# Second attention of a two-layer block: the row maxima handed back in two halves, one per batch element

### What is the reference?

```python
def _L1_xattn_ref(q, k, v):
    HEADS = 16
    MASKED_BIAS = -10000.0
    ...
    scores = jnp.einsum('bhqd,bhkd->bhqk', qh, kh) / math.sqrt(hd)
    qi = jnp.arange(Sq)[:, None] + (Sk - Sq)
    ki = jnp.arange(Sk)[None, :]
    causal = ki <= qi
    scores = jnp.where(causal[None, None], scores, jnp.asarray(MASKED_BIAS, scores.dtype))
    attn = jax.nn.softmax(scores, axis=-1)
    out = jnp.einsum('bhqk,bhkd->bhqd', attn, vh)
...
x = x + jnp.tanh(g_xattn[0]) * _L0_xattn_ref(_layernorm(x, axis=-1), ctx_2048, ...)
x = x + jnp.tanh(g_ffn[0]) * _L0_ffn_ref(_layernorm(x, axis=-1), ...)
x = x + jnp.tanh(g_xattn[1]) * _L1_xattn_ref(_layernorm(x, axis=-1), ctx_2048, ctx_2048)
x = x + jnp.tanh(g_ffn[1]) * _L1_ffn_ref(_layernorm(x, axis=-1), ...)
```

### Which lines change?

The chain of the maxima is made per batch element: `maxg`, `neg_g`, `parts_m`, `rows_m` and `masked_p` are laid out with the batch element before the heads, unit `m` becomes `m0` (after `r3`) and `m1` (after `r7`), and each is sent by a transfer of its own with a semaphore of its own. `s0` and `s1` wait for the first half, `s2` and `s3` for the second. The orders of the turns are rewritten. The 16 copies of value tiles go from GpSimd to ScalarE, the exponentials of the masked weights are done per batch element, the weights of the last part are loaded at turn 5 instead of turn 1, and turned in turns 6 and 7 only. The queue reads the stacks of a turn without waiting for the maxima first, and sends both halves after them. GpSimd's order in a turn is now: `split_unit`, `add_heads`, `low_values`, `rstd_pair`, first half of the maxima, `add_heads`, `low_values`, second half.

```diff
-        TURN_LEAD = "d0 r0 r1 e d1 r2 r3 d2 r4 r5 r6 r7 d3 m b2 t2".split()
-        TURN_0 = "s0 r0 r1 s1 r2 r3 q v0 b3 t3 r4 r5 s2 r6 r7 v1 l b4 m t4 s3 v2 o v3".split()
-        TURN_1 = "s0 q r0 r1 l- r2 r3 s1 r4 r5 v0 r6 r7 s2 v1 o- l b m t s3 v2 o v3".split()
-        TURN_4 = "s0 q r0 r1 l- r2 r3 s1 r4 r5 v0 r6 r7 s2 v1 o- l m s3 w0 v2 o v3".split()
-        TURN_5 = "s0 q r0 r1 l- r2 r3 s1 r4 r5 v0 r6 r7 s2 v1 o- l m s3 w3 v2 o v3".split()
-        TURN_6 = "s0 r0 r1 l- r2 r3 s1 r4 r5 v0 r6 r7 s2 v1 o- l w1 m s3 w4 v2 o v3".split()
-        TURN_7 = "s0 l- w2 o- s1 w5 v0 x0 s2 x1 v1 l w6 s3 w7 v2 w8 o v3 l+".split()
+        TURN_LEAD = "d0 r0 r1 e d1 r2 r3 d2 r4 r5 r6 m0 r7 d3 b2 m1 t2".split()
+        TURN_0 = "s0 r0 r1 s1 v0 r2 r3 q v1 s2 b3 m0 t3 r4 r5 s3 l r6 r7 v2 o b4 m1 t4 v3".split()
+        TURN_1 = "s0 q s1 r0 r1 v0 l- r2 r3 v1 o- s2 m0 r4 r5 s3 l r6 r7 v2 b o m1 t v3".split()
+        TURN_4 = "s0 q s1 r0 r1 v0 l- r2 r3 v1 o- s2 m0 r4 r5 s3 l r6 r7 v2 o m1 v3".split()
+        TURN_6 = "s0 s1 r0 r1 v0 l- r2 r3 v1 o- s2 m0 r4 r5 s3 l w0 r6 r7 v2 w3 o m1 w1 v3".split()
+        TURN_7 = "s0 l- w4 s1 v0 o- w2 x0 v1 s2 x1 l w5 s3 w6 v2 o w7 w8 v3 l+".split()
...
+            def send_maxima(g, b):
+                sp.wait_ge(g_used, ring_number(g, ("max", b)) + 1)
+                sp.dma_start(Qg[(g + 1) % 3][MAXROW:MAXROW + 3, :, b, :], rows_m[:, b, :]).then_inc(gmax_rows[b], 16)
             for g in TURNS1:
                 n = g + 2
-                if g == 0:
+                if g == -1:
+                    send_maxima(g, 0)
+                    read_stack(1, Qg, g_scratch, 0, GROUPS + 1)
+                    send_maxima(g, 1)
                     sp.wait_ge(down_done, PERIODS * STEPS)
                 if g >= 0 and n < GROUPS:
-                    sp.wait_ge(gmax_rows, 16 * (g + 1))
...
-                if 0 <= g + 1 < GROUPS:
-                    sp.wait_ge(g_used, ring_number(g, ("max",)) + 1)
-                    sp.dma_start(Qg[(g + 1) % 3][MAXROW:MAXROW + 3].rearrange("t h b s -> t (h b) s"), rows_m[:]).then_inc(gmax_rows, 16)
-                if g == 1:
+                if 0 <= g and g + 1 < GROUPS:
+                    send_maxima(g, 0)
+                    send_maxima(g, 1)
+                if g == 5:
...
+            def split_maxima(g, b):
...
+                pool.wait_ge(g_used, ring_number(g, ("row", b, 3)) + 1)
+                chain(nc.gpsimd.tensor_scalar(neg_g[:, b], maxg[:, b], floor[:, 0:1], -1.0, ALU.max, ALU.mult))
+                nc.gpsimd.tensor_scalar(masked_p[:, n % 3, b], neg_g[:, b], MASKED * 4.0, 0.0, ALU.add, ALU.min).then_inc(masked_in, 1)
+                chain(nc.gpsimd.tensor_copy(parts_m[:, b, 0], neg_g[:, b]))
+                chain(nc.gpsimd.tensor_tensor(res_m[:, b], neg_g[:, b], parts_m[:, b, 0], ALU.subtract))
+                chain(nc.gpsimd.tensor_copy(parts_m[:, b, 1], res_m[:, b]))
+                nc.gpsimd.tensor_tensor(parts_m[:, b, 2], res_m[:, b], parts_m[:, b, 1], ALU.subtract).then_inc(gmax_split, 1)
...
...
+            value_tile(0)
             for g in range(GROUPS):
-                act.wait_ge(masked_in, g + 1)
-                nc.scalar.activation(masked_p[:, g % 3], masked_p[:, g % 3], ACT.Exp, scale=0.25).then_inc(masked_ready, 1)
+                masked_weight(PER_GROUP * g)
...
+                    if cc == 0:
+                        value_tile(PER_GROUP * g + 1)
...
+                    if cc == 1:
+                        masked_weight(PER_GROUP * g + 1)
...
-                    if cc == 2:
+                    if cc == 1:
                         copy_out(PER_GROUP * g)
-                    if cc == (3 if g == 0 else 2) and g + 3 < GROUPS:
+                    if cc == (3 if g == 0 else 1) and g + 3 < GROUPS:
                         turn_queries(g + 3)
+                    if cc == 3 and g + 1 < GROUPS:
+                        value_tile(PER_GROUP * (g + 1))
...
-                        pe.wait_ge(gmax_rows, 16 * (g + 1))
+                        pe.wait_ge(gmax_rows[b], 16 * (g + 1))
```

More of the change, by code:

```diff
@@ L259, in program @@
         XF_lo = late_sb("XF_lo", [128, 2, 2, BLK], FP32R)
-        out_g = late_sb("out_g", [128, 2, 512], FP32)
+        maxg = late_sb("maxg", [128, PER_GROUP, L1_HEADS], FP32)
         num_g = late_sb("num_g", [128, 2, L1_HEADS, L1_HD], FP32)
@@ L265, in program @@
         rden_g = late_sb("rden_g", [128, 2, L1_HEADS], FP32)
-        maxg = late_sb("maxg", [128, L1_HEADS, PER_GROUP], FP32)
+        neg_g = late_sb("neg_g", [128, PER_GROUP, L1_HEADS], FP32)
+        res_m = late_sb("res_m", [128, PER_GROUP, L1_HEADS], FP32)
+        parts_m = late_sb("parts_m", [128, PER_GROUP, 3, L1_HEADS], BF16)
+        rows_m = late_sb("rows_m", [3 * L1_HEADS, PER_GROUP, 128], BF16)
+        masked_p = late_sb("masked_p", [128, 3, PER_GROUP, L1_HEADS], FP32)
+        between = late_sb("between", [128, 416], FP32)
         C1 = late_sb("C1", [128, B, D], FP32)
+        out_g = late_sb("out_g", [128, 2, 512], FP32)
         phase = ctx.enter_context(ExitStack())
@@ L271, in program @@
             Kg.append(tmp(f"Kg{i}", [STACK + 3, L1_HEADS, PER_GROUP, S], BF16))
[L272 to L276, removed]
         probs_g = tmp("probs_g", [128, 2, 8, S])
@@ L325, in program @@
         kq_step = sem("kq_step"); kq_split = sem("kq_split"); kq_stored = sem("kq_stored"); kg_ones = sem("kg_ones")
-        g_stack = [sem(f"g_stack{i}") for i in range(3)]; gmax_step = sem("gmax_step"); gmax_split = sem("gmax_split"); gmax_rows = sem("gmax_rows")
+        g_stack = [sem(f"g_stack{i}") for i in range(3)]; gmax_step = sem("gmax_step"); gmax_split = sem("gmax_split"); gmax_rows = [sem(f"gmax_rows{i}") for i in range(PER_GROUP)]
         masked_ready = sem("masked_ready"); c1_hi_done = sem("c1_hi_done"); c1_lo_done = sem("c1_lo_done")
@@ L381, in made @@
             eng.wait_ge(front_ready, lift(b, rb, "unit", front_count(n, "unit")))
-        TURN_LEAD = "d0 r0 r1 e d1 r2 r3 d2 r4 r5 r6 r7 d3 m b2 t2".split()
-        TURN_0 = "s0 r0 r1 s1 r2 r3 q v0 b3 t3 r4 r5 s2 r6 r7 v1 l b4 m t4 s3 v2 o v3".split()
-        TURN_1 = "s0 q r0 r1 l- r2 r3 s1 r4 r5 v0 r6 r7 s2 v1 o- l b m t s3 v2 o v3".split()
-        TURN_4 = "s0 q r0 r1 l- r2 r3 s1 r4 r5 v0 r6 r7 s2 v1 o- l m s3 w0 v2 o v3".split()
-        TURN_5 = "s0 q r0 r1 l- r2 r3 s1 r4 r5 v0 r6 r7 s2 v1 o- l m s3 w3 v2 o v3".split()
-        TURN_6 = "s0 r0 r1 l- r2 r3 s1 r4 r5 v0 r6 r7 s2 v1 o- l w1 m s3 w4 v2 o v3".split()
-        TURN_7 = "s0 l- w2 o- s1 w5 v0 x0 s2 x1 v1 l w6 s3 w7 v2 w8 o v3 l+".split()
-        ORDERS = [TURN_LEAD, TURN_0, TURN_1, TURN_1, TURN_1, TURN_4, TURN_5, TURN_6, TURN_7, ["o-"]]
+        TURN_LEAD = "d0 r0 r1 e d1 r2 r3 d2 r4 r5 r6 m0 r7 d3 b2 m1 t2".split()
[4 more added lines that the diff above has]
+        TURN_7 = "s0 l- w4 s1 v0 o- w2 x0 v1 s2 x1 l w5 s3 w6 v2 o w7 w8 v3 l+".split()
+        ORDERS = [TURN_LEAD, TURN_0, TURN_1, TURN_1, TURN_1, TURN_4, TURN_4, TURN_6, TURN_7, ["o-"]]
         def turn1(g):
@@ L401, in turn1 @@
                 k = int(u[1:]) if u[1:].isdigit() else None
-                seq.append({"s": ("scores", k), "v": ("values", k), "r": rows[k] if u[0] == "r" else None, "q": ("q", g + 2), "m": ("max",),
+                seq.append({"s": ("scores", k), "v": ("values", k), "r": rows[k] if u[0] == "r" else None, "q": ("q", g + 2), "m": ("max", k),
                             "b": ("back", g + 4 if k is None else k), "t": ("statistics", g + 4 if k is None else k), "w": ("weights", k), "x": ("features", k), "d": ("down", k), "e": ("early",),
@@ L633, in _ @@
             store_unit(GROUPS + 1)
-            read_stack(1, Qg, g_scratch, 0, GROUPS + 1)
+            def send_maxima(g, b):
+                sp.wait_ge(g_used, ring_number(g, ("max", b)) + 1)
+                sp.dma_start(Qg[(g + 1) % 3][MAXROW:MAXROW + 3, :, b, :], rows_m[:, b, :]).then_inc(gmax_rows[b], 16)
             for g in TURNS1:
                 n = g + 2
-                if g == 0:
+                if g == -1:
+                    send_maxima(g, 0)
+                    read_stack(1, Qg, g_scratch, 0, GROUPS + 1)
+                    send_maxima(g, 1)
                     sp.wait_ge(down_done, PERIODS * STEPS)
                 if g >= 0 and n < GROUPS:
-                    sp.wait_ge(gmax_rows, 16 * (g + 1))
                     if n >= 3:
@@ L645, in _ @@
                     read_stack(n, Qg, g_scratch, 0, GROUPS + n)
-                if 0 <= g + 1 < GROUPS:
-                    sp.wait_ge(g_used, ring_number(g, ("max",)) + 1)
-                    sp.dma_start(Qg[(g + 1) % 3][MAXROW:MAXROW + 3].rearrange("t h b s -> t (h b) s"), rows_m[:]).then_inc(gmax_rows, 16)
-                if g == 1:
-                    sp.wait_ge(gmax_rows, 16 * (g + 2))
+                if 0 <= g and g + 1 < GROUPS:
+                    send_maxima(g, 0)
+                    send_maxima(g, 1)
+                if g == 5:
                     for i in range(2):
@@ L827, in _ @@
```

(66 more changed lines are left out.)

### What did one profiled run look like?

The page is one execution under the profiler, slowest core; times in us unless marked ns, Lnnn a source line. Parts: engine busy times, 40 slices in busy tenths (PEclk is TensorE's granted clock), DMA queues, the critical chain, the costliest instruction groups (busy, mean ns, idle before and its releaser), DMA issues.

```text
span 1003.0 us, 18438 instructions
## 1 busy us (share of the span) xinstructions
PE 899.5 (90%) x6039; PEld 659.4 (66%) x6039; DVE 732.9 (73%) x1280; ACT 428.0 (43%) x703; POOL 401.2 (40%) x542
## 2 busy tenths in 40 slices
PE   4699999999886869999999999999998677788998
PEld 3355555565444658888888888888886455556775
DVE  6778787878884555899679967997677656676654
ACT  5166665656446223232323233333452233446553
POOL 7755454546125013323233333232486545644000
PEclk9599999999977879999999999999999889999999
DMA  6322222222102156323232323213444546530011
GB/s 188 102 91 74 89 75 85 79 82 85 52 2 66 31 119 159 111 62 108 65 104 63 106 67 106 64 63 103 147 110 126 112 104 149 114 81 3 1 42 42
DMA packets 70872, 86.04 MB, mean 86 GB/s; under 512 B 19690, under 2 KB 54794, under 8 KB 67738
## 3 DMA queue, kind: packets, MB, share of 16 engines
q1 hardware_dynamic: 66922, 82.76, 30.3%
q10 hardware_dynamic: 3888, 2.49, 0.9%
HBM read 68.60 MB, written 16.02 MB: 84 GB/s over the span
## 4 chain that ended last, share of the span: by engine, by line
PE 70%; DVE 10%; DMA 9%; POOL 5%; issue 3%; ACT 1%; SPq 1%; DVEq 0%; ACTq 0%; POOLq 0%
PE psum L1897 12%; PE psum L1899 12%; PE psum L1898 12%; PE psum L1830 6%; PE psum L2210 4%; PE psum L1816 4%; DMA Qst<-max_rows 4%; DVE row_max L1274 3%; PE psum L1788 3%; DMA Qg<-rows_m 3%; PE psum L2053 2%; PE psum L2182 2%; PE psum L2056 2%; PE psum L1803 2%; PE psum L1910 1%
## 5 line engine op out<-in xcount | busy, mean ns | idle before, releaser
L808 POOL TENSOR_TENSOR hid_lo<-hid,hid_hi 128x512 fp32r<-128x512 f32 x96 | 127.8, 1332 | 288.0 <-ACT hid_hi L1068 287.9
L1274 DVE TENSOR_REDUCE row_max<-psum 128x2 f32<-128x512 f32 x256 | 159.7, 683 | 25.4 <-PE psum L1788 24.9
L1897 PE MATMUL psum<-XT_hi,wgu_hi 128*128 128x512 f32 x384 | 154.9, 403 | 0.1
L1899 PE MATMUL psum<-XT_hi,wgu_lo 128*128 128x512 f32 x384 | 150.8, 393 | 0.0
L1898 PE MATMUL psum<-XT_lo,wgu_hi 128*128 128x512 f32 x384 | 150.4, 392 | 0.0
L999 ACT ACTIVATE probs<-psum 128x1024 f32<-128x1024 f32 x128 | 124.3, 1022 | 56.0 <-PE psum L1816 55.9
L1108 ACT ACTIVATE silu_g<-psum 128x512 f32<-128x512 f32 x96 | 57.5, 599 | 167.8 <-PE psum L1899 165.5
L1420 DVE TENSOR_TENSOR gated<-psum,silu_g 128x512 f32<-128x512 f32 x96 | 66.1, 689 | 79.0 <-PE psum L1899 58.4
L1788 PE MATMUL psum<-Kst,Qst 96*128 96x256 bf16 x512 | 93.3, 286 | 13.7 <-DMA Kst<-st_scratch 8.0
L1816 PE MATMUL psum<-Qst,Kst 128*128 128x256 bf16 x512 | 80.2, 282 | 14.4 <-DMA Qst<-max_rows 14.1
L1428 DVE TENSOR_TENSOR hid<-gated,share 128x512 f32<-128x512 f32 x96 | 80.3, 837 | 4.6 <-DMA share<-comb_scratch 4.6
(11 more groups left out here) (292 smaller groups left out, 1720.5 us busy)
## 6 DMA issues: line engine op xcount, KB each, us to landing
share<-comb_scratch SPq DMA_DIRECT2D x64, 192.0 KB, 3.0
share<-comb_scratch SPq DMA_DIRECT2D x64, 128.0 KB, 3.1
st_scratch<-parts SPq DMA_DIRECT2D x16, 384.0 KB, 2.7
share<-comb_scratch SPq DMA_DIRECT2D x64, 64.0 KB, 2.6
Qst<-st_scratch SPq DMA_DIRECT2D x16, 192.0 KB
Kst<-st_scratch SPq DMA_DIRECT2D x16, 192.0 KB
raw_gu<-_L_ffn_gate_up_proj_dram SPq DMA_DIRECT2D x32, 96.0 KB, 2.1
raw_d<-in_L_ffn_down_proj_dram SPq DMA_DIRECT2D x16, 192.0 KB, 2.9
```

The lines of the kernel that those rows point to most:

```text
L808: nc.gpsimd.tensor_tensor(hid_lo[:, rs % 3, :], hid[:, rs % 2, :], hid_hi[:, rs % 3, :].bitcast(FP32), ALU.subtract).then_inc(hid_lo_done, 1)
L1274: nc.vector.tensor_reduce(row_max[:, h, :], front_bank(n + h).rearrange("p (t m) -> p t m", t=2), AX.X, ALU.max).then_inc(front_used, 1)
L1897: mm(out_ap, w_hi_ap, m_hi, start=first, stop=False)
L1899: return mm(out_ap, w_lo_ap, m_hi, start=False, stop=final)
```

### What were the times without the change?

| | us |
|---|---|
| median of 3 runs | 1006.16 |
| the three runs | 1004.6, 1006.16, 1007.04 |
| the profiled execution | 1004.84 |
| its span | 1003.0 |
| TensorE busy in the span | 899.5 |
| VectorE busy | 732.9 |
| ScalarE busy | 428.0 |
| GpSimd busy | 401.2 |

### What was predicted before the run?

The prediction took no engine to be full and the closed chain of the maxima to cause TensorE's waits. Its terms, 12 + 3 + 2 - 4 = 13 us less, led from 1006.2 to 993 us, range 984 to 1002.

### What happened to the run time?

Slower: a run takes 1.6% more time than it did.

The changed kernel takes 1020.69 us (median of 4 runs, 1019.98 to 1024.23) against 1005.38 us (4 runs): ratio 1.0159, 95% interval 1.0132 to 1.0186. It is slower by 15 us, or 1.6%, clear of the noise; the forecast was 993. The profiled execution took 1020.11 us, with a span of 1018.4 us against 1003.0.

The account below looks back on a forecast made before the run.

Parts of the forecast that it names:

- The transfer's wait goes: TensorE's seven waits for the transfer of the maxima's rows: about 12 of 13.2 us were expected to go.
- Some 3 of the 6.6 us: TensorE's four waits for GpSimd's parts: some 3 of 6.6 us to go, with v2, b and o before m1.
- Added work lies in the gaps: Extra work on GpSimd, VectorE and ScalarE was expected to fit their idle time, none being above 68% busy.
- The strongest way to the other side: Queue waits for a late query store, held ScalarE delays exponentials: 3 us net loss in seven turns, about 1010 us; slower 0.05.
- The price of 4 us: Added cost of 4 us: first half sent behind the queue's stack reads, and GpSimd having more to do before m0.
- 2 us from a higher clock: TensorE's clock at 0.95 instead of 0.85 over the first stretch's 25.75 us, through shorter pauses: about 2 us less.

### Why was the prediction wrong?

**The main cause.** TensorE takes its units in the order of a list, and the change put the transpose of the first half of the maxima (`m0`) in the middle of the turn, before GpSimd can have its input ready. TensorE then stands there, 2.7 us in each of turns 1 to 3 and 4.8 us in turn 4, with score products behind it that run at once when it is done. Its waits for GpSimd's parts between 765 and 945 us went from 6.6 to 26.9 us. With `m0` moved behind the next three units, and nothing else changed, the kernel took 1007.24 us, ratio 1.0013 (0.9995 to 1.0030) to the kernel before, where the change as made has 1.0159 (1.0132 to 1.0186): some 14.7 us of the 16. Turns 1 to 6, from the first score product of turn 1 to that of turn 7, took 101.3 us in it, 111.6 in the change as made and 104.6 before. ScalarE's new tasks, the eight more chains, ring units and transfers are all in that run, so they are not the main cause. What was left of the loss in that run lies behind the turns (below).

**The transfer's wait goes: right.** I forecast that about 12 of the 13.2 us of TensorE's waits for the transfer of the maxima would go; 12.9 went. That alone says nothing of the end, because the wait was one link of a closed chain, and the next link took it over. In turn 0 the new order also shows a wait that the forecast did not have: TensorE waits 3.9 us for the second stack of queries (7.3 us for the stacks in all, 3.3 before).

**"Some 3 of the 6.6 us" of the waits for GpSimd's parts also go: wrong, and this is the step that failed.** I looked at the second half, `m1`, which has `v2`, `b` and `o` ahead of it, and did not do the same for `m0`. That GpSimd "has more to do before m0" was named, but only as a share of a 4 us price and worked out from no row. The chain before had the number, in turn 4 (`q`, which turns the queries of a later group, then GpSimd's split of them, then the maxima; start, us, what):

```profile
862.18 0.46 PE psum L2012 x4
...
864.14 0.62 POOL parts_g L786
...
872.19 0.41 POOL neg_g L882
```

That is 10 us from `q` to the start of the maxima, and some 8 of them are GpSimd's list (turn 4 has a second rstd in it). The units that the new order puts between `q` and `m0` are shorter: in turn 2 after, they run from 826.20 to 833.1, 6.9 us, and the parts come at 835.7, 9.5 us behind `q`. The term was 3 us less and measured 20 us more (6.6 to 26.9).

**"Added work lies in the gaps", from busy shares up to 68%: wrong reasoning.** GpSimd is busy 60.9 of 111.6 us in turns 1 to 6 and still sets the pace, because its pauses lie where it has nothing to do yet (3.9 us in turn 2, waiting for VectorE's copy of `q`), and its work lies between `q` and the deadline. Two tries at reordering the producer only moved the wait. With the first half moved ahead of GpSimd's other work, `m0` waited 0.75 us a turn, and the kernel took 1019.8 us, ratio 1.0140: rstd came later, ScalarE held for it, and `v2`, the third product with the values, waited 2.4 us in each of four turns for ScalarE's exponentials. With ScalarE's copy of the queries moved behind the third exponential as well, the kernel took 1017.4 us, ratio 1.0118: `m1` then waited 2.3 us, since GpSimd worked 9.3 us without a pause from the first half to the end of the second. The strongest way to the other side that I named was that the queue waits for a store, and that ScalarE, held at the query copy by GpSimd, delays the exponentials, for 1010 us. Its ScalarE half is what the first of these runs shows; in the kernel as changed no wait of TensorE from 750 to 935 us is for ScalarE, and only 0.3 us is for the transfer of the maxima. The loss came by another way.

The Trainium skill, PSUM — Partial Sum Buffer, "Engine vs sequencer instructions", says that the queues of ScalarE, VectorE and GpSimd are strict FIFO and that matmuls start and complete in program order. By that rule a unit whose input is late holds all behind it; the trace agrees, with 2.72 us at `m0` ahead of ready products.

**The price of 4 us, for sending behind the stack reads and for GpSimd's longer list: right in kind, wrong in its parts.** TensorE waited 0.3 us for the transfer; the half that leaves in the middle of a turn has the rest of it to land. With `m0` three units later 2.0 us of that wait came back, and with the tail mended as well 4.9 us. GpSimd's list is the failed step above.

**2 us from a higher clock: not seen.** By its own rows the step gives 2.7 us and not 2 (25.75 us at 0.95 instead of 0.85). The granted clock in turns 1 to 6 went from 0.93 to 0.94 of 2.4 GHz, and in turn 0 it fell from 0.89 to 0.74, with waits of 3.9 us each for the second stack and for `m0`. The new waits cost clock as the old ones did: behind the wait of 4.8 us in turn 4 a group of four score products took 0.63 us instead of 0.39 until 881 us, as it did before behind the 4.3 us for the transfer at 843.50. Nothing was gained.

**The tail was left out of the sum.** Turn 7 and what follows took 99.1 us instead of 93.4, 5.8 of the 15.4 us by which the spans differ. It does not add to the 14.7 us above: moving `m0` gave back more than the turns had lost and left the tail at 98.9 us. The new turn 7 puts ScalarE's copy of a result before the high part of the features, so the low part comes late (TensorE waits 2.0 us for it, 1.2 before), and puts two weight units behind the last result, so the feed-forward part starts behind VectorE's statistics (the rows below). With `m0` later and beside that turn 7 and ScalarE's two copies nearly as before, the kernel took 1002.6 us, ratio 0.9967 (0.9952 to 0.9983); turn 7 and the rest took 93.7 us. The chain there in the changed kernel (start, us, what):

```profile
934.63 0.44 DVE stats_x L1630
...
935.19 0.66 DVE w3T L1620
935.85 0.33 DVE w3T L1622
936.18 0.33 DVE w3T L1623
...
936.56 3.68 PE psum L2230 x8
```

The first eight products took 3.68 us, against 1.97 us before; most were recorded with 0.63 us instead of 0.40, so they ran at the lower clock (behind a wait of 1.2 us for VectorE's `w3T`). The mean granted clock of turn 7 and the rest was 0.95, and 0.99 before. Putting the weights back alone, with `m0` left where the change has it, measured 1019.5 us, ratio 1.0134: not told apart from the changed kernel. In that run turn 7 has its old order and ScalarE's copy is still early: turn 7 took 14.7 us (14.8 in the changed kernel, 11.7 before), and what follows 81.3 us (84.4 and 81.7). That points to ScalarE's copy for the 3.1 us of turn 7 and to the place of the weight units for the 2.6 us behind it; it is one trace, and the three edits that together give 4.6 us were not tried one by one.

What the whole change is worth is then small: with both faults mended the kernel is 0.33% faster than before, 3 us and not 13. With the old orders of TensorE in turns 0 to 6 and both halves side by side it took 1034.8 us, ratio 1.0270: the second half then waits 3.6 us for GpSimd in each of turns 1 to 3, and the products behind that wait run at the lower clock (mean 0.85 in turns 1 to 6).

### What carries over to other kernels?

When a hand-over is moved forward in an engine's list, price it on the producer's side: add up everything in the producer's list from its last forced wait to the result, and compare that with the consumer's work ahead of the new place. Here the wait that was taken out of a closed chain went to the next link, and that link's busy share of 55% (60.9 of 111.6 us) did not show that it had no slack. Where the consumer stands, try first to move its unit back past work that is ready: here that gave back 14.7 us, and reordering the producer, whose other results have deadlines of their own, at most 4 (ratio 1.0118 against 1.0159, with intervals that overlap).

### What did the runs show that was not expected?

The same work of TensorE, in the same kernel, differs by 14 us with the place, in each of seven turns, of one transpose that takes 0.22 us. And between 16 and 32 columns the time of GpSimd's short instructions hardly depends on their size: on 16 columns one took 0.20 to 0.36 us, on 32 columns 0.21 to 0.41 us. So half a chain costs nearly as much as a whole one, 1.7 us (833.96 to 835.69 in turn 2 after) against 1.9 us (833.62 to 835.55 before), and the two halves of a turn together cost 3.5 us.
